# Transposing the normalised activations with VectorE and DMA in a fused state-space and channel mixer

**Profiler page.** The page is one execution under the profiler, slowest core; times in us unless marked ns, Lnnn a source line. Parts: engine busy times, 40 slices in busy tenths (PEclk is TensorE's granted clock), DMA queues, the critical chain, the costliest instruction groups (busy, mean ns, idle before and its releaser), DMA issues.

```text
span 957.2 us, 12735 instructions
## 1 busy us (share of the span) xinstructions
PE 918.3 (96%) x4160; PEld 744.4 (78%) x4160; DVE 772.8 (81%) x1387; ACT 549.1 (57%) x881; POOL 338.1 (35%) x532
## 2 busy tenths in 40 slices
PE   5669999999999999999999999999999999999995
PEld 4547788888888888888888888888888888888884
DVE  6879797896969879696997969789696978969673
ACT  4446574655656556575655657465565646555533
POOL 2541344423244442334433233442323444232404
PEclk9899999999999999999999999999999999999999
DMA  8010111101111011111101111110111101001002
GB/s 318 1 44 1 45 45 40 43 7 44 44 44 44 3 43 42 44 44 44 44 0 44 44 44 44 44 44 0 44 44 44 44 27 46 16 2 44 1 1 88
DMA packets 18455, 39.35 MB, mean 41 GB/s; under 512 B 896, under 2 KB 896, under 8 KB 17920
## 3 DMA queue, kind: packets, MB, share of 16 engines
q1 hardware_dynamic: 18432, 39.07, 10.9%
HBM read 22.29 MB, written 16.78 MB: 41 GB/s over the span
## 4 chain that ended last, share of the span: by engine, by line
PE 89%; DVE 6%; POOL 2%; DVEq 1%; ACT 1%; issue 1%; DMA 0%; SPq 0%; POOLq 0%; ACTq 0%
PE kr L225 12%; PE kr L224 12%; PE kr L226 12%; PE av L224 6%; PE av L225 6%; PE av L226 6%; PE zb L224 5%; PE zb L226 5%; PE zb L225 5%; PE bb L225 5%; PE bb L226 5%; PE bb L224 4%; PE tr L284 3%; PE tr L272 3%; DVEq L595 1%; DVE x1n L681 1%
## 5 line engine op out<-in xcount | busy, mean ns | idle before, releaser
L842 POOL TENSOR_TENSOR smalls<-smalls 128x2 f32<-128x2 f32 (+2 forms) x116 | 39.5, 341 | 524.1 <-DVE smalls L596 524.1
L594 DVE BATCH_NORM_STATS2 smalls<-x 128x6 f32<-128x512 f32 x192 | 130.9, 682 | 25.3 <-POOL x L866 20.2
L657 DVE SCALAR_TENSOR_TENSOR mixf<-x1T,vecs,mixf 128x512 f32<-128x512 f32 x128 | 91.6, 746 | 48.6 <-ACT mixf L457 48.6
L464 ACT CAST mix_hi<-mixf 128x512 fp32r<-128x512 f32 x124 | 71.8, 616 | 69.4 <-DVE mixf L657 69.3
L224 PE MATMUL kr<-mix_hi,wk_hi 128*128 128x512 f32 x256 | 101.7, 397 | 3.6 <-issue 3.6
L225 PE MATMUL kr<-mix_lo,wk_hi 128*128 128x512 f32 x256 | 102.7, 401 | 0.0
L226 PE MATMUL kr<-mix_hi,wk_lo 128*128 128x512 f32 x256 | 101.1, 395 | 0.0
L224 PE MATMUL kr<-wr_hi,mix_hi 128*128 128x512 f32 x240 | 98.2, 409 | 0.0
L226 PE MATMUL kr<-wr_hi,mix_lo 128*128 128x512 f32 x240 | 95.5, 398 | 0.0
L225 PE MATMUL kr<-wr_lo,mix_hi 128*128 128x512 f32 x240 | 95.4, 397 | 0.0
L662 DVE TENSOR_TENSOR mix_lo<-mixf,mix_hi 128x512 fp32r<-128x512 f32 x124 | 83.8, 679 | 14.1 <-ACT mix_hi L464 14.0
(11 more groups left out here) (176 smaller groups left out, 2373.0 us busy)
## 6 DMA issues: line engine op xcount, KB each, us to landing
x<-in_x_dram SPq DMA_DIRECT2D x15, 1024.0 KB, 5.0
out_dram<-x SPq DMA_DIRECT2D x15, 1024.0 KB, 4.3
x<-in_x_dram SPq DMA_DIRECT2D x4, 256.0 KB, 3.4
x<-in_w_d_dram SPq DMA_DIRECT2D x1, 1024.0 KB, 6.5
x<-in_w_k_dram SPq DMA_DIRECT2D x1, 1024.0 KB, 11.3
sig<-in_w_r_dram SPq DMA_DIRECT2D x1, 1024.0 KB, 13.2
mixf<-in_w_v_dram SPq DMA_DIRECT2D x1, 1024.0 KB, 15.2
out_dram<-x SPq DMA_DIRECT2D x4, 256.0 KB, 2.0
```

The lines of the kernel that those rows point to most:

```text
L464: nc.scalar.copy(mix_hi[:, c, :], mixf[:, c, :]).then_inc(mixhi_done, 1)
L594: v.bn_stats(stats[:, kind, tb % 2, :], in_ap).then_inc(bn, 1)
L657: v.scalar_tensor_tensor(mixf[:, c, :], x1T[:, c, 1:], mu, mixf[:, c, :], ALU.mult, ALU.add).then_inc(mixf_done, 1)
```

**Starting point.**

| | before |
|---|---|
| median of 3 runs (lowest, highest) | 960.09 us (959.77, 960.78) |
| span of the profiled execution | 957.2 us |
| TensorE matmul (PE) busy | 918.3 us, 96% |
| TensorE weight load (PEld) busy | 744.4 us, 78% |
| VectorE (DVE) busy | 772.8 us, 81% |
| ScalarE (ACT) busy | 549.1 us, 57% |
| GpSimd (POOL) busy | 338.1 us, 35% |
| DMA, mean over the span | 41 GB/s |
| chain that ended last | PE 89%, DVE 6%, POOL 2% |

**Reference program.**

```python
def _L0_attn_ref(x, A, Wb, bb, Wc, bc, Wd, bd, Wdelta, bdelta):
    delta = softplus(einsum('btc,ch->bth', x, Wdelta) + bdelta)
    A_bar_log = delta * -softplus(A)
    B_bar = delta * (einsum('btc,ch->bth', x, Wb) + bb)
    A_log_cum = clip(cumsum(A_bar_log, axis=1), -20.0, 20.0)
    A_log_cum_shifted = concatenate([zeros, A_log_cum[:, :-1, :]], axis=1)
    h = exp(A_log_cum) * cumsum(B_bar * exp(-A_log_cum_shifted), axis=1)
    return einsum('bth,hc->btc', h, Wc) + bc + einsum('btc,cd->btd', x, Wd) + bd

def _L0_ffn_ref(x, W_r, W_k, W_v, mu_r, mu_k):
    x_prev = x shifted by one step in time
    xr = mu_r * x + (1.0 - mu_r) * x_prev
    xk = mu_k * x + (1.0 - mu_k) * x_prev
    r = sigmoid(einsum('btc,dc->btd', xr, W_r))
    k_act = square(relu(einsum('btc,dc->btd', xk, W_k)))
    return r * einsum('btc,dc->btd', k_act, W_v)

x = x + layernorm(_L0_attn_ref(layernorm(x), ...))
x = x + layernorm(_L0_ffn_ref(layernorm(x), ...))
```

**Change tried.** For tiles 2 to 15, `xn` (all four blocks, 128 x 2048) is transposed in place in 32 x 32 blocks by one VectorE instruction. Then 16 DMAs from SBUF to SBUF, on the SyncE queue, carry the 32-row bands to their places in a new buffer `xTs`: each DMA moves 32 partitions x 16 pieces of 32 float32, which is 128 bytes a piece, 64 KB a DMA and 1 MB a tile. The copies to `xT_hi` and the subtractions to `xT_lo` read `xTs` in SBUF instead of PSUM, and they stand later in the order of ScalarE and VectorE. All four `xn` blocks are made one after another. Tiles 0 and 1 keep the TensorE transposes. `bbar` loses its own buffer and shares that of `cum`.

```diff
 P = 128
 TILE = 512
 TB = TILE // P
+Q = 32
+QUADS = P // Q
+MOVED = 16 * QUADS * QUADS
 EPS = 1e-5
 CLIP = 20.0
 SOFTPLUS_MAX = 30.0
...
         x = sb("x", [P, 2, TB, DM])
         x1 = sb("x1", [P, 2, TB, DM])
         xn = sb("xn", [P, TB, DM])
+        xTs = sb("xTs", [P, TB, CH, P])
         xT_hi, xT_lo = sb("xT_hi", [P, CH, TILE], F32R), sb("xT_lo", [P, CH, TILE], F32R)
         x1n = sb("x1n", [P, TB, DM])
         x1T = sb("x1T", [P, CH, TILE + 1])
...
         mixf = sb("mixf", [P, CH, TILE])
         soft = sb("soft", [P, TILE])
         delta = sb("delta", [P, TILE])
-        bbar = sb("bbar", [P, TILE])
         cum = sb("cum", [P, TILE + 1])
+        bbar = cum[:, 0:TILE]
         h_hi, h_lo = sb("h_hi", [P, TILE], F32R), sb("h_lo", [P, TILE], F32R)
 
         smalls = sb("smalls", [P, 4 * 2 * 6 + 4 * TB * 5 + 3 * TB + 2 * CH + 2 + 2 * NB + NB * CH])
...
         ve = [sem(f"ln{i + 1}_vare") for i in range(4)]
         nm = [sem(f"ln{i + 1}_scales") for i in range(4)]
         xn_done, xhi_done, xlo_done = sem("xn_done"), sem("xT_hi_done"), sem("xT_lo_done")
+        xn_turned, s_xT = sem("xn_blocks_transposed"), sem("xT_moved")
         u2_done, x1_done, x1n_done, evac_done = sem("u2_done"), sem("x1_done"), sem("x1n_done"), sem("x1T_done")
         x1c_done = sem("x1T_col0")
         prev_done, mixf_done, mixhi_done, mix_split = sem("prev_scaled"), sem("mixf_done"), sem("mix_hi_done"), sem("mix_split")
...
             for n in range(6, 9):
                 load_weight(n)
 
+            def move_xT(t):
+                sp.wait_ge(xn_turned, t - 1)
+                sp.wait_ge(xlo_done, 4 * t)
+                turned = xn[:, :, :].rearrange("p b (c k) -> p (b c) k", c=CH)
+                moved = xTs[:, :, :, :].rearrange("p b c k -> p (b c) k")
+                for g in range(QUADS):
+                    for q in range(QUADS):
+                        sp.dma_start(moved[q * Q:(q + 1) * Q, :, g * Q:(g + 1) * Q],
+                                     turned[g * Q:(g + 1) * Q, :, q * Q:(q + 1) * Q]).then_inc(s_xT, 16)
+
             def step(t, par, j, more):
+                if not isinstance(t, int) or t < NT - 1:
+                    move_xT(t + 1)
                 if more:
 
                     sp.wait_ge(x1_done, 4 * t + 4)
...
                 three(att_bank(t, tb)[:, :], [(h_hi[:, hs], h_lo[:, hs], wc_hi[:, :], wc_lo[:, :])],
                       first=False).then_inc(att_ready, 1)
 
-            def att(t, t1_next):
+            def att(t):
 
                 for tb in range(TB):
                     att_x(t, tb)
                     att_h(t, tb)
-                    if t1_next:
-                        t1(t + 1, tb)
 
             def t1(t, tb, after_t2=True):
                 pe.wait_ge(xn_done, 4 * t + tb + 1)
...
                     att_h(t, 1)
                     att_x(t, 2)
                     att_h(t, 2)
-                    t1(t + 1, 0)
-                    t1(t + 1, 1)
                     att_x(t, 3)
                     att_h(t, 3)
-                    t1(t + 1, 2)
-                    t1(t + 1, 3)
                     pe.wait_ge(s_kr_split, 2)
                     pe.wait_ge(s_wsplit, 5)
                 else:
                     proj(t, (w_done, 4 * t - 7), (w_done, 4 * t - 6))
                     k_product(u)
-                    att(t, t1_next=more)
+                    att(t)
                 r_product(u, 0)
                 r_product(u, 1)
                 r_product(u, 2)
-                t2(t, 0, more)
-                t2(t, 1, more)
+                t2(t, 0, after_t1=False)
+                t2(t, 1, after_t1=False)
                 r_product(u, 3)
-                t2(t, 2, more)
-                t2(t, 3, more)
+                t2(t, 2, after_t1=False)
+                t2(t, 3, after_t1=False)
                 for tb in V_ORDER:
                     v_product(u, tb)
 
...
 
             def xT_hi_block(t, tb):
 
-                act.wait_ge(t1_ready, 4 * t + tb + 1)
-                nc.scalar.copy(xT_hi[:, :, tb * P:(tb + 1) * P],
-                               t1_bank(t, tb)[:, :].rearrange("p (c k) -> p c k", c=CH)).then_inc(xhi_done, 1)
+                if isinstance(t, int) and t < 2:
+                    act.wait_ge(t1_ready, 4 * t + tb + 1)
+                    source = t1_bank(t, tb)[:, :].rearrange("p (c k) -> p c k", c=CH)
+                else:
+                    if tb == 0:
+                        act.wait_ge(s_xT, MOVED * (t - 1))
+                    act.wait_ge(att_ready, 4 * (t - 1) + tb + 1)
+                    source = xTs[:, tb, :, :]
+                nc.scalar.copy(xT_hi[:, :, tb * P:(tb + 1) * P], source).then_inc(xhi_done, 1)
 
             def u2_block(t, par, tb):
                 if tb % 2 == 0:
...
                 if more:
                     xn_block(t + 1, 0)
                     xn_block(t + 1, 1)
+                    xn_block(t + 1, 2)
                 k_square(u, 3)
-                mix_round(u, 1, 0)
-                mix_round(u, 1, 1)
                 if more:
-                    xT_hi_block(t + 1, 0)
-                mix_round(u, 1, 2)
-                mix_round(u, 1, 3)
-                if more:
-                    xn_block(t + 1, 2)
-                    xT_hi_block(t + 1, 1)
                     xn_block(t + 1, 3)
-                    xT_hi_block(t + 1, 2)
+                for c in range(CH):
+                    mix_round(u, 1, c)
                 u2_block(t, par, 0)
                 u2_block(t, par, 1)
-                if more:
-                    xT_hi_block(t + 1, 3)
                 sigmoid(u, 0)
                 u2_block(t, par, 2)
                 u2_block(t, par, 3)
...
                 sigmoid(u, 2)
                 x1T_block(t, par, 0)
                 x1T_block(t, par, 1)
+                if more:
+                    xT_hi_block(t + 1, 0)
+                    xT_hi_block(t + 1, 1)
+                    xT_hi_block(t + 1, 2)
                 sigmoid(u, 3)
                 x1T_block(t, par, 2)
                 x1T_block(t, par, 3)
+                if more:
+                    xT_hi_block(t + 1, 3)
                 for c in range(CH):
                     scale_prev(t, 0, c)
                 for c in range(CH):
...
             def xT_lo_block(t, tb):
                 dve.wait_ge(xhi_done, 4 * t + tb + 1)
                 ks = slice(tb * P, (tb + 1) * P)
-                v.tensor_tensor(xT_lo[:, :, ks], t1_bank(t, tb)[:, :].rearrange("p (c k) -> p c k", c=CH),
-                                xT_hi[:, :, ks].bitcast(F32), ALU.subtract).then_inc(xlo_done, 1)
+                if isinstance(t, int) and t < 2:
+                    source = t1_bank(t, tb)[:, :].rearrange("p (c k) -> p c k", c=CH)
+                else:
+                    source = xTs[:, tb, :, :]
+                v.tensor_tensor(xT_lo[:, :, ks], source, xT_hi[:, :, ks].bitcast(F32), ALU.subtract).then_inc(xlo_done, 1)
+
+            def turn_xn(t):
+                dve.wait_ge(xn_done, 4 * t + 4)
+                xn_all = xn[:, :, :].rearrange("p b d -> p (b d)")
+                v.transpose(xn_all, xn_all).then_inc(xn_turned, 1)
 
             def softplus_clamp(t):
                 dve.wait_ge(z_ready, t + 1)
...
                 dve.wait_ge(c_done, t + 1)
                 v.tensor_tensor(soft[:, :], cum[:, 1:], cum[:, 0:TILE], ALU.subtract).then_inc(dc_done, 1)
                 dve.wait_ge(b_ready, t + 1)
+                dve.wait_ge(dc_done, t + 1)
                 v.scalar_tensor_tensor(bbar[:, :], b_bank[:, :], bb_v, delta[:, :], ALU.add, ALU.mult).then_inc(bbar_done, 1)
 
             def recurrence(t, par):
...
                 mix(u, 1, 2)
                 mix(u, 1, 3)
                 k_lo(u, 3)
+                if more:
+                    turn_xn(t + 1)
                 mix_rest(u, 1, 0)
                 ln2_stats(t, par, j, 0)
-                if more:
-                    xT_lo_block(t + 1, 0)
                 mix_rest(u, 1, 1)
                 ln2_stats(t, par, j, 1)
                 mix_rest(u, 1, 2)
-                if more:
-                    xT_lo_block(t + 1, 1)
                 mix_rest(u, 1, 3)
                 ln2_stats(t, par, j, 2)
-                if more:
-                    xT_lo_block(t + 1, 2)
                 ln3_stats(t, par, 0)
                 ln2_stats(t, par, j, 3)
                 ln3_stats(t, par, 1)
-                if more:
-                    xT_lo_block(t + 1, 3)
                 x1n_block(t, par, 0)
                 x1n_block(t, par, 1)
                 ln3_stats(t, par, 2)
                 ln3_stats(t, par, 3)
                 x1n_block(t, par, 2)
                 x1n_block(t, par, 3)
+                if more:
+                    for tb in range(TB):
+                        xT_lo_block(t + 1, tb)
                 mix(t, 0, 0)
                 for c in range(CH):
                     if c < CH - 1:
```

**Predicted.** The prediction took TensorE's back-to-back matmuls to bound the kernel: 960.1 us, less 24.6 us of removed transposes, plus 5 us for late inputs, gives 940.5, say 941 us. The range was 934 to 998 us.

**Outcome.** Change in run time: +2.9%.

| | before | after |
|---|---|---|
| median (lowest, highest) | 959.93 us (959.66, 960.78), 4 runs | 988.04 us (985.62, 990.04), 4 runs |
| ratio to before, 95% interval | | 1.0289 (1.0272 to 1.0305) |
| span of the profiled execution (its own time) | 957.2 us | 988.2 us (990.04 us) |
| TensorE matmul busy | 918.3 us, 96% | 910.8 us, 92% |
| VectorE busy | 772.8 us, 81% | 821.8 us, 83% |

The account below looks back on a forecast made before the run.

Parts of the forecast that it names:

- TensorE sets the time: In each step, TensorE's matmuls run back to back for 56.63 us and bound the kernel.
- all of its transposes lie on the path: TensorE's four xn block transposes, 0.44 us per group of four, leave 14 steps: 24.6 us off the end.
- VectorE stays nearly level: VectorE's added transpose is offset by four xT_lo subtractions moving into a 3.13 us gap.
- a charge of 0.4 us a step: For r products and t2 transposes coming 1.3 to 1.8 us earlier while inputs hardly do: 5 us in all.
- 2.2 us expected: Estimated length of VectorE's in-place transpose, placed at 541.7 us where VectorE has no gap.
- the four `xT_lo` subtractions: On VectorE, 0.6 us each, to move into the gap of 3.13 us ahead of 565.92 us.
- the sum of the prediction: Whole kernel: 960.1 - 24.6 + 5 = 940.5 us, say 941.
- the DMAs are the risk: The xT tile's DMAs have 17.5 us; break-even is near 30 ns a piece, expected just in time.
- The way to the slower side that the prediction named: Tile lands about 8 us late; TensorE waits some 4 us in 14 steps, about 995 us; slower overall: 0.36.
- 15 to 25 ns expected: Expected DMA time for each 128-byte piece of a tile, with about 2 us to land.
- the forecast of a gain: Whole kernel at 941 us; chance 0.60 of being faster by over 0.2%.

**Why the prediction was wrong.**

**That TensorE sets the time and that all of its transposes lie on the path.** The chain of waits showed TensorE back to back at 56.63 us a step, and the prediction took 4 x 0.44 us from it in 14 steps, 24.6 us. The transposes did go. But TensorE's row of work was only the longer of two loops of nearly equal length. The other runs from the softplus clamp through VectorE's scans, sums and norms, with GpSimd and ScalarE in between, to `x1n`, and from there through TensorE's `t2`, v products and z projection back to the clamp; the removed transposes are not on it. Its parts add up to 19.74 + 14.60 + 6.44 us in the kernel before, and to 14.73 us for the last, measured in a run where TensorE had no slack there: 55.5 us, as an estimate, beside TensorE's 56.6 us. So, by this estimate, the removal was worth at most 1.1 us a step, about 16 us, and only if nothing was added to that loop. The chain that ended last names one loop and says nothing of how close the next one is.

**That VectorE stays nearly level, with a charge of 0.4 us a step. This is the step that failed, and the main cause of the outcome.** The kernel became slower because VectorE's transpose stands, in full, on the way from one step to the next. Its size was right (2.2 us expected, 2.30 us measured). What was wrong was to set it off against the four `xT_lo` subtractions that leave the same stretch for a later gap. The transpose goes where VectorE has no gap and on the way to `mix_lo`, the sums and `x1n`. The subtractions had mostly filled time in which VectorE waits for GpSimd anyway: with them gone, the stretch from `mix_lo` to `x1n` shrinks by 0.49 us and not by 2.4, as the wait for GpSimd's addition ahead of layer norm 3 grows from 0.37 to 1.76 us and the wait for its scales ahead of `x1n` from 1.11 to 1.73 us. And where they went, between `x1n` and the clamp, VectorE's gap is used up: with them there and no full transpose the step took 56.26 us, only 0.4 us less than before. In sum the step grows by 2.07 us, 14 x 2.07 = 29 us, where the sum of the prediction had it shrink by 1.36. (Its charge of 0.4 us in 14 steps is 5.6 us and not 5, which changes nothing.) About 4 of the 29 us are TensorE's clock: it stood at 1.2 GHz in three stretches of 3.4 us, which cost 1.4 us each, where the kernel before ran its steps at 2.4 GHz throughout. With the transpose cut short these stretches were gone as well. Why the clock fell in these steps and not in others is open. With the transpose cut from 2048 to 32 columns and all else as in the change, the kernel took 955.59 us instead of 988.04. With the transpose alone added to the kernel before, TensorE's transposes kept and no DMA for them, it took 986.72 us. Both say the same: 2.1 to 2.3 us of VectorE at this place cost 26 to 32 us, and TensorE's transposes bring next to nothing while it stands.

**That the DMAs are the risk.** The way to the slower side that the prediction named, a tile landing 8 us late at 45 ns a piece, is not how the kernel came to be slower. A piece cost 13.7 ns, a little under the 15 to 25 ns expected, the 16 issues took 10.8 us, and the data was there some 5 us early. With the 128-byte pieces replaced by one plain DMA of the same megabyte the kernel took 988.55 us, no different. The time lies inside the range, 934 to 998 us, but for a reason that the prediction did not have; the forecast of a gain was wrong.

**What was not in the prediction: the race between VectorE and GpSimd.** After the change the pair of `x1n` takes 2.92 us instead of 1.00, because GpSimd's addition starts 0.03 us earlier where it used to start 0.62 us later, and each of VectorE's two instructions does not finish until one of GpSimd's is over. In the kernel before the pair took 1.00 us in seven of the twelve inner steps; in the other five its second instruction was held, and the pair took about 2.1 us. The Trainium skill, SBUF — State Buffer, section "Who interferes with whom", says that a VectorE instruction in a two-port mode and a GpSimd instruction exclude each other and that the one issued first holds the ports to its end; the trace agrees, with 1.00 us a pair when VectorE is first by 0.62 us and 2.92 when it is second; starts closer than that the rows do not order, as the held second instructions of the kernel before start 0.02 to 0.05 us ahead of GpSimd's. It looks like 1.9 us a step and is hardly a cause: with GpSimd made to wait so that VectorE wins, the kernel took 986.71 us against 988.04, since the addition then comes later and the next statistics wait for it. The kernel before says the same: from the start of the first `x1n` to the end of the last it took 6.33 us in the steps with a held instruction and 6.51 us in those without. What remains is 0.3 us a step (6.44 us on average before, 6.75 after), about 4 us.

**What stays open.** With no full transpose by any engine and the copies at their old places the kernel took 972.88 us, slower than before. Its parts are seen: a subtraction that now reads SBUF and takes 1.75 us beside GpSimd's addition, and up to five stretches of 3.4 us with TensorE at 1.2 GHz, which are the steps of 58.2 to 59.0 us among others of 56.8 to 57.5 us. What moving the copies back would bring without that subtraction was not run, and why the clock fell in those steps is not known. That removing TensorE's transposes alone, with everything else free, would reach about 944 us was worked out from the stretches and not run; every kernel that left them out came with other changes.

**What to carry to other kernels.**

Before work is moved off the engine that the chain of waits names, find the next loop: cut a step at points that every loop passes, and see how short each part gets in a run where nothing holds it (here 14.73 us from `x1n` to the clamp, and 15.86 us in the kernel before); the difference, 1.1 us, is how much can go before the next loop takes over. Charge an added instruction in full if it sits in a gapless stretch ahead of a chain of small dependent instructions, and do not credit what leaves a stretch in which that engine waits for another, since that was filler. A blocked instruction in a trace is a cause only if unblocking it brings time; test that before it is blamed.

**What the runs showed of the hardware.**

- VectorE's in-place transpose of 128x2048 float32 in 32 x 32 blocks took 2.302 to 2.307 us in all 14 executions, and 0.20 us for 128x32.
- 1 MB from SBUF to SBUF in 128-byte pieces by 16 DMAs took 10.8 us to issue, 0.67 us each, and 13.7 ns of a DMA engine's time a packet; one DMA of 8 KB rows landed in 4.5 us. The Trainium skill, DMA: Bandwidth & Descriptors, section "Why small descriptors are slow (HBM only)", says that SBUF-to-SBUF transfers are spared the penalty of small pieces. This trace does not agree: the pieces added 1,619 us of the DMA engines' time, 116 us a tile, and the one plain DMA of the same megabyte 0.146 x 16 x 986.3 - 0.109 x 16 x 957.2 = 635 us, 45 us a tile. So the pieces took 2.5 times the engine time; they were only off the path.
- A VectorE subtraction with both sources in SBUF took 1.75 us when it started during a GpSimd addition of two SBUF tensors; with one source in PSUM it took 0.69 us, started during the same addition. The same section of SBUF — State Buffer in the Trainium skill says that two SBUF inputs contend with a GpSimd instruction that reads SBUF; the trace agrees.
- TensorE's granted clock fell to 1.2 GHz for 3.4 us at a time, three times in the steps of the changed kernel and five times with the copies at their old places; such a stretch made its step about 1.4 us longer. TensorE waited for `x1n` 31.7 us in all in the one and 27.1 us in the other. From 105 us to the last steps it never fell in the kernel before, where that wait was 4.8 us, and not with the cut transpose either, where it was 15.7 us.
